# Feed-forward output behind the projection in the last bodies, and the last gelu by quarters

**Profile.** How to read it: one execution, slowest core, us unless ns; L and a number is a source line. 1 busy time by engine, 2 the same in 40 slices (tenths; PEclk the granted TensorE clock), 3 DMA queues, 4 the chain that set the end, 5 groups by cost and what they waited for, 6 DMA issues and landing times. The chain is left out here.

```text
span 798.1 us, 18835 instructions
## 1 busy us (share of the span) xinstructions
PE 648.3 (81%) x6780; PEld 487.5 (61%) x6780; DVE 475.6 (60%) x1126; ACT 464.2 (58%) x814; POOL 460.5 (58%) x457
## 2 busy tenths in 40 slices
PE   6044999899424988999999999999999999986653
PEld 6043777777302765767767767667667767765452
DVE  3995786866313453676667666656766775564531
ACT  2663776566231426566775785766676766665733
POOL 3428886663263778748749749729739708604022
PEclk9999999999856999999999999989999999996766
DMA  8512555236212424233223223223222313200000
GB/s 292 209 56 55 141 142 157 76 76 64 60 30 79 134 72 131 74 90 107 67 84 120 64 88 108 72 78 107 80 84 82 106 44 114 88 2 14 2 13 14
DMA packets 52809, 69.32 MB, mean 87 GB/s; under 512 B 9360, under 2 KB 30352, under 8 KB 51824
## 3 DMA queue, kind: packets, MB, share of 16 engines
q1 hardware_dynamic: 48176, 58.81, 23.9%
q0 software_dynamic: 4544, 9.32, 5.5%
HBM read 58.26 MB, written 9.83 MB: 85 GB/s over the span
## 5 line engine op out<-in xcount | busy, mean ns | idle before, releaser
L664 POOL TENSOR_TENSOR b_act<-b_su,stage 128x512 f32<-128x512 f32 x128 | 161.2, 1274 | 111.0 <-DVE b_su L1382 98.0
L1382 DVE TENSOR_TENSOR b_su<-ps,b_silu 128x512 f32<-128x512 f32 x128 | 87.5, 689 | 120.3 <-PE ps L1518 59.1
L1678 PEld LDWEIGHTS ps_out<-wdn,b_act 128*128 128x128 f32 x1088 | 141.8, 192 | 26.5 <-issue 6.5
L1678 PE MATMUL ps_out<-wdn,b_act 128*128 128x128 f32 x1088 | 145.3, 277 | 5.5 <-POOL b_act L664 5.5
L920 ACT ACTIVATE b_silu<-ps 128x512 f32<-128x512 f32 x136 | 81.2, 597 | 99.7 <-PE ps L1518 98.5
L691 POOL DMA_INDIRECT a_rows<-x_rows,slot_token x78 | 93.5, 1198 | 47.0 <-issue 17.5
L713 POOL DMA_INDIRECT stage<-y_slots,idx_u x64 | 61.1, 955 | 41.6 <-DMA y_slots<-a_y 23.4
L877 ACT ACTIVATE a_r<-ps,b1T 128x256 f32<-128x256 f32 x156 | 61.4, 476 | 21.9 <-PE ps L1518 18.7
L1516 PE MATMUL ps<-w,stage 128*128 x312 | 55.4, 219 | 6.8 <-DVE stage L1273 6.4
L744 POOL TENSOR_TENSOR w<-w 128x512 f16<-128x512 f32 x32 | 36.3, 1157 | 34.1 <-ACT w L974 34.1
L1516 PE MATMUL ps<-B_hi,wgu_u 128*128 128x512 f16 x136 | 52.9, 389 | 2.0 <-DVE b_su L1382 2.0
(11 more groups left out here) (289 smaller groups left out, 1598.5 us busy)
## 6 DMA issues: line engine op xcount, KB each, us to landing
stage<-comb_rows SPq DMA_DIRECT2D x256, 128.0 KB, 3.0
y_slots<-a_y SPq DMA_DIRECT2D x39, 128.0 KB
stage<-a_w SPq DMA_DIRECT2D x2, 1024.0 KB, 11.2
x_rows<-a_rows SPq DMA_DIRECT2D x8, 256.0 KB, 2.3
cxC_f<-ctxT SPq DMA_DIRECT2D x8, 256.0 KB, 3.9
out<-a_r SPq DMA_DIRECT2D x8, 256.0 KB, 3.1
a_rows<-x_rows,slot_token POOLq DMA_INDIRECT x78
a_r<-ctxT SPq DMA_DIRECT2D x1, 1024.0 KB, 5.7
```

The lines of the kernel that those rows point to most:

```text
L664: pool.tensor_tensor(b_act[:, n % RING, :], b_su[:, q % RING, :], b_sp[:, q % RING, :], ALU.mult)\
L1382: TT(b_su[:, q % RING, :], u_bank(n), b_silu[:, n % 2, :], ALU.mult).then_inc(b_u_used, 1)
L1678: last = pe.matmul(ps_out[:, t], b_act[:, n % RING, t], wdn[:, e * P:(e + 1) * P], start=(e == 0 and j == 0), stop=(e == NP - 1), skip_gro ...
```

**Old kernel.**

- median of 3 runs: 796.23 us
- profiled execution, own time: 799.93 us
- its span in the trace: 798.1 us
- granted TensorE clock, mean: 0.933
- TensorE busy: 648.3 us (81%)
- VectorE busy: 475.6 us (60%)
- ScalarE busy: 464.2 us (58%)
- GpSimd busy: 460.5 us (58%)

**Reference program.**

```python
x = x + tanh(g_xattn[1]) * xattn(layernorm(x), ctx)      # C: scores, softmax, values, then ctx @ W_O + b_O
x = x + tanh(g_ffn[1]) * ffn(layernorm(x))               # D

def ffn(x, W1, b1, W2, b2):
    h = jnp.einsum('bsd,fd->bsf', x, ternary(W1)) + b1   # 128 -> 512
    h = gelu(h, approximate=False)
    return jnp.einsum('bsf,df->bsd', h, ternary(W2)) + b2
```

**Modification.** The table S gets two more versions that differ from it in `d_out` and `d_update` alone (slot 9 for 5), for body 8 (LAST) and for bodies 9 and 10 (ENDS); the store of the result is asked for in slot 13 for 9. For the last chunk ScalarE copies the high part of each quarter right behind that quarter's gelu, VectorE computes the four low parts (GpSimd before), and the 32 matmuls of the output run quarter by quarter, each quarter behind its low part, with the row block in the inner loop.

```diff
-        S = dict(..., d_out=5, d_update=5, ...)
+        MIDDLE = dict(..., d_out=5, d_update=5, ...)
+        LAST = dict(..., d_out=9, d_update=9, ...)
+        ENDS = dict(..., d_out=9, d_update=9, ...)
+        def slots(i):
+            return MIDDLE if i < NC else LAST if i == NC else ENDS
...
             for i in range(NC + 3):
...
+                S = slots(i)
...
-                    if e == S["d_update"] + 4 and has(E):
+                    if e == min(S["d_update"] + 4, PAIRS - 1) and has(E):
                         store(E)
...
-                    if has(E) and S["gelu_lo"] <= e < S["gelu_lo"] + 2:
+                    if 0 <= E < NC - 1 and S["gelu_lo"] <= e < S["gelu_lo"] + 2:
                         gelu_lo(E, 2 * (e - S["gelu_lo"]))
                         gelu_lo(E, 2 * (e - S["gelu_lo"]) + 1)
...
+            def gelu_hi_quarter(c, k):
+                act.wait_ge(d_g_ready, FC * c + k + 1)
+                at_least(act, d_y_ready, c)
+                act.activation(d_gh[:, k, :], d_g[:, k, :], ACT.Copy).then_inc(d_gh_ready, 1)
...
-                    if has(E) and S["gelu_hi"] <= e < S["gelu_hi"] + 2:
+                    if 0 <= E < NC - 1 and S["gelu_hi"] <= e < S["gelu_hi"] + 2:
                         gelu_hi(E, e - S["gelu_hi"])
...
                 if has(D):
-                    for k in range(FC - 1):
+                    for k in range(FC):
                         gelu(D, k)
-                if has(D):
-                    gelu(D, FC - 1)
+                        if D == NC - 1:
+                            gelu_hi_quarter(D, k)
...
+            def gelu_lo_quarter(c, k):
+                dve.wait_ge(d_gh_ready, 2 * c + k + 1)
+                at_least(dve, d_y_ready, c)
+                TT(d_gl[:, k, :], d_g[:, k, :], d_gh[:, k, :], ALU.subtract).then_inc(d_gl_ready, 1)
...
+                if D == NC - 1:
+                    for k in range(FC):
+                        gelu_lo_quarter(D, k)
                 if has(C):
                     shift(C, 0)
...
+            def d_out_quarters(c):
+                take(BANK["d_out"], d_y_used, c + 1)
+                for k in range(FC):
+                    pe.wait_ge(d_gl_ready, FC * c + k + 1)
+                    for j in range(JT):
+                        t = slice(j * P, (j + 1) * P)
+                        w = wt2[:, k * P:(k + 1) * P]
+                        pe.matmul(m("d_out")[:, t], d_gh[:, k, t], w, start=(k == 0 and j == 0), stop=False,
+                                  skip_group_check=True)
+                        last = pe.matmul(m("d_out")[:, t], d_gl[:, k, t], w, start=False, stop=(k == FC - 1),
+                                         skip_group_check=True)
+                last.then_inc(d_y_ready, 1)
...
                     if has(E) and e == S["d_out"]:
-                        d_out(E)
+                        (d_out_quarters if E == NC - 1 else d_out)(E)
```

More of the change, by code:

```diff
@@ L433, in xchunk @@
             return x_sb[:, bass.ds(c * JT, JT), :]
-        S = dict(scores0=16, probs_T3=0, weighted=(1, 2), heads_norm=(1, 1), norm_C=0, rstd_C=1,
+        MIDDLE = dict(scores0=16, probs_T3=0, weighted=(1, 2), heads_norm=(1, 1), norm_C=0, rstd_C=1,
                  normalise_C=2, T_C=3, C_hi=3, C_lo=3, q_pe=5, q_act=6, q_lo=7, ctx_hi=0, ctx_lo=1, k_pe=6,
@@ L444, in build_flamingo @@
                  route=12, score=12, groups=12, mask=13, top=15, gather=17)
+        LAST = dict(scores0=16, probs_T3=0, weighted=(1, 2), heads_norm=(1, 1), norm_C=0, rstd_C=1,
+                 normalise_C=2, T_C=3, C_hi=3, C_lo=3, q_pe=5, q_act=6, q_lo=7, ctx_hi=0, ctx_lo=1, k_pe=6,
+                 k_act=8, k_lo=9, masks=11, v_pe=8, v_dve=7, gelu_hi=0, gelu_lo=2, d_out=9, d_update=9, o_T=3,
+                 o_hi=5, o_lo=5, project=6, c_update=7, norm_D=7, rstd_D=8, normalise_D=9, T_D=11, D_hi=13,
+                 D_lo=14, weigh=4, combine=5, norm_B=6, rstd_B=6, normalise_B=8, T_B=10, B_hi=10, B_lo=10,
+                 route=12, score=12, groups=12, mask=13, top=15, gather=17)
+        ENDS = dict(scores0=16, probs_T3=0, weighted=(1, 2), heads_norm=(1, 1), norm_C=0, rstd_C=1,
+                 normalise_C=2, T_C=3, C_hi=3, C_lo=3, q_pe=5, q_act=6, q_lo=7, ctx_hi=0, ctx_lo=1, k_pe=6,
+                 k_act=8, k_lo=9, masks=11, v_pe=8, v_dve=7, gelu_hi=0, gelu_lo=2, d_out=9, d_update=9, o_T=3,
+                 o_hi=5, o_lo=5, project=6, c_update=7, norm_D=7, rstd_D=8, normalise_D=9, T_D=11, D_hi=13,
+                 D_lo=14, weigh=4, combine=5, norm_B=6, rstd_B=6, normalise_B=8, T_B=10, B_hi=10, B_lo=10,
+                 route=12, score=12, groups=12, mask=13, top=15, gather=17)
+        def slots(i):
+            return MIDDLE if i < NC else LAST if i == NC else ENDS
         def has(c):
```

**Estimate beforehand.** In the last three bodies one chain of short steps was taken to set the end, so work leaving it comes off almost whole: 3.1 + 1.9 + 5.1 = 10.1 us. Forecast 786.3 us, range 783.0 to 790.5.

**Outcome.** The kernel now needs 0.84% less time.

With the change the kernel takes 790.53 us (median of 9 runs, 787.36 to 792.06), before 797.08 us (9 runs, 794.44 to 799.39): ratio 0.9916, 95% interval 0.9899 to 0.9934. It is faster by 6.6 us; 10.1 us were forecast.

The account below looks back on a forecast made before the run.

Parts of the forecast that it names:

- Body with the last attention chunk: Projection's 12 matmuls run ahead of the feed-forward output's 32, so residual update, norm, key masks and scores start about 3.1 us earlier.
- The way to the other side that the prediction named: TensorE keeps the lower clock through key, values, scores and transposes, doubling about 10 us of matmuls; near 797 us, slower 0.01.
- Body after it: In the next body, the projection's low part, done at 768.10, is used at about 769.7 instead of 771.59: 1.9 us.
- End: Last gelu by quarters: ScalarE 5.2 us, one VectorE pass, eight matmuls; output at 788.7 instead of 793.93, some 5.1 us earlier.

**Why the prediction was right in direction and too large in size.**

The kernel became faster by 6.6 us (797.08 to 790.53), 10.1 us were forecast, as a sum of three terms that all came off one chain of waits. Two terms held, one of them with more than was forecast; the third, for the body with the last attention chunk, was given back by TensorE's clock. That is the main cause of the shortfall: the move in that body alone, without the rest of the change, took 798.33 us against 797.10 us before (ratio 1.0014, 0.9990 to 1.0038). The time lies at the upper edge of the range that was stated (783.0 to 790.5 us), and in part by luck, since the end gave 0.84 us more than its term.

- **Body with the last attention chunk, forecast -3.1 us; in the traces -2.81 us up to the norm of D and +4.65 us behind it, so +1.84 us.** The step itself is right: the residual update no longer waits for 32 matmuls and a two-step update, and the key masks and scores come 2.8 us earlier. The 0.3 us that are missing there lie in VectorE's second pass of that update, which took 1.04 us for 0.75 (GpSimd worked beside it, from 722.38 to 723.54 us, and was idle beside it before). What failed is the next thought, that everything behind moves with them at its old length. The same scores, weighted sums and transposes that took 4.02 us in the chain before took 7.13 us after, since the granted clock was 0.50 under them and no longer 0.97: 3.1 of the 4.65 us. Some 1.2 us more were lost under the hidden layer and the second scores ahead of them, at 0.51 where it had been 0.91. What TensorE did just before: with the change its first and second transposes of the probabilities stood apart (8 at 742.02 us, 8 at 744.33 us), and from 740.70 to 744.33 us it was busy 1.62 of 3.63 us; then the clock was 0.50. Before, all 16 ran in one piece of 3.34 us from 750.18 us, and from 752.60 us the clock was 0.97.
- **That it is the clock** is shown by giving TensorE more to do: 23 matmuls whose result nobody reads, in its idle stretches of that body, made the kernel with the change 6.3 us faster (784.22 us; ratio to before 0.9823, 0.9781 to 0.9866), with a granted clock of 1.00 from the scores through the weighted sums. The added work also shifts these pieces in time, and no run parts the two. The part of the body behind the first transposes of the probabilities went from 19.75 to 15.00 us.
- **The way to the other side that the prediction named was the right mechanism, at other places than it named and in part only.** It feared the lower clock, for want of the 32 matmuls ahead, under key, values, scores and transposes, and 10 us lost. The key's three matmuls did run at 0.50 (722.08 to 723.36 us; 0.99 from 729.08 to 732.70 us before), but the chain didn't wait for them: the key was ready at 724.87 us, and GpSimd took it up at 727.00 us, behind the norm. The values ran at 1.00 (723.49 to 724.35 us), and the first scores were at 0.50 before the change too (742 to 746 us). The loss came later, from the hidden layer and the second scores on, and most of it some 20 us behind the key, under the transposes and weighted sums. And it was taken as a thing that happens whole or not at all, when a part of it belonged into the likeliest sum.
- **Body after it, forecast -1.9 us, -1.87 us in the traces.** Low part to residual update went from 4.18 to 2.31 us. The lower clock under the projection's 12 matmuls was in the sum, and the moved output fitted beside the norm.
- **End, forecast -5.1 us, -5.94 us in the traces.** First gelu to last update of D went from 12.45 to 6.51 us. ScalarE needed 5.07 us for the four pairs (5.2 forecast). Most of the difference is the last step: from the end of the last low part to the update's start it took 0.7 us, and 1.2 us in the forecast's own times (787.5 to 788.7), since the eight matmuls were costed at the lower clock of before and ran at the upper one (their neighbours 0.056 us apart, 0.106 before). With the quarters alone, and both outputs in their old slots, the kernel took 790.48 us (ratio 0.9917, 0.9889 to 0.9944): as much as the whole change.
- **The sum.** +1.84 - 1.87 + 0.09 - 5.94 + 0.01 = -5.87 us in the traces, within the interval of the runs. The two spans differ by 11.6 us, which would have seemed to confirm the 10.1; but 5.73 us of that lie ahead of the first changed instruction. The forecast's own sums are off by 0.1 to 0.2 us, which changes nothing: its times give 3.2 us for the first term (731.16 less 727.95) and 5.2 us for the third (793.93 less 788.7), and 796.23 less 10.1 is 786.1, not 786.3.

The Trainium skill ("TensorE: Matmul & The Clock Gate", Part 1, "What's actually happening") puts the penalty of this clock's ramp, the matmuls that run slow until the clock is released, under 1% of a typical kernel's span. What was lost here is no such ramp at the start but a fall to the lower level late in the kernel; it is of that size, 4.65 of 797 us or 0.6%, and still more than the step was to gain (3.1 us).

What stays open: why the clock came back 4 us after the scores began in the old order (746 us) and only 7 us after them in the new one (740.7 us); why it then stayed at 0.50 through 9 us of unbroken work in the new one; and whether the whole change is slower than the change without the move in that body (790.53 against 789.42 us, with intervals that overlap).

**What to carry to other kernels.**

Where TensorE waits much, as in the tail of a pipeline, moving work out of the chain may change the clock under the matmuls behind it, and that can cost more than the move gains, as it did here. Before such a move, read the granted clock in windows along the chain, and put a price on the pieces at either level. An idle gap of TensorE can be worth filling with work of no use, as the 23 matmuls here were (6.3 us). And compare two traces from a mark just ahead of the change, not by their spans.

**What the runs showed of the hardware that was not expected.**

- In these traces TensorE's busy time does not tell its clock: from 744.33 to 753.40 us after the change it was busy 9.07 of 9.07 us and was granted 0.50 throughout; in a window of the kernel with 17 added matmuls ahead of the scores it was busy 5.11 of 5.31 us at 1.00.
- The way of the clock through body 8 repeats between executions for the same order of work (first transposes of the probabilities to those of the attention output 19.75 us with the whole change; statistics to the latter 51.21 us there and 51.03 us with the move alone; 49.37, 49.52 and 49.48 us in three kernels with the old order), but not always: in one execution, that of the kernel with the 17 matmuls alone, it was going down as the body began, and the first part took 2.4 us longer.
- VectorE's pass that adds the projection to x (128x512, float32) in that body took 0.75 us in the three kernels with the old order, where GpSimd was idle beside it, and 1.04 us in four of the five with the moved output, where a subtraction of 128x512 on GpSimd overlapped it (722.38 to 723.54 us beside 723.05 to 724.09 us after the change). In the fifth the two began 0.05 us apart, and it took 1.65 us. No run parts the overlap from the other differences.
